# A two-layer gated attention and expert kernel: the opening in another order, and four smaller moves

## What was changed

The list of steps opens with `head_order`: rows 0 to 3 are loaded by two queues (SyncE and ScalarE issue), normalised and turned, and the first half of the queries is made; rows 4 to 7 and the second half move into the `ST` steps of row 0, and the keys and values of row 1 move in between its neighbour's `SN` steps. Splits of `wv` and `wo` come after the keys. ScalarE issues half of the first strips, and strips of the high part go before the low part is there. GpSimd makes constants that are wanted later after the first masked queries; those of the first row of each half of the batch order are made in two halves. `PR` is split in two, and its second part, `PB`, `PM`, `PC` go into the steps of row 1. Eight `SN` heads of the next row, not four, go before the first `ST`, in both layers. The splits `V` of the first experts' weights move from `ST` steps 4 and 7 of rows 6 and 7 to step 11 of row 6 and 3, 6, 9 of row 7. The zeroing of `x_slots` moves from `MT` of the second layer's first row into the first expert stage.

```diff
+def head_order():
+    transposes, keys, values = context(0)
+    rows = [("LX", 0, b) for b in range(4)]
+    return ([("LS", 0, 0), rows[0], ("AW", 0, 0), rows[1], rows[2], ("AW", 0, 1), rows[3], ("Q", 0, 0, 0), ("Q", 0, 0, 1)]
+            + transposes + [("QL",), ("LS", 0, 1)] + keys + [("KL", 0), ("PF", 0), ("AW", 0, 2)] + values
+            + [("PR", 0), ("AW", 0, 3)] + context(1)[0])
...
 def attention_order(layer):
-    order = [("SN", n0, h) for h in range(H)] + [("MT", n0)] + [("SN", n0 + 1, h) for h in range(4)]
+    order = []
+    for h in range(H):
+        order.append(("SN", n0, h))
+        if layer == 0:
+            order += {3: [("KP", 1, 0)], 6: [("KP", 1, 1), ("KL", 1)], 9: context(1)[2]}.get(h, [])
+    order += [("MT", n0)] + [("SN", n0 + 1, h) for h in range(8)]
     for b in range(B):
         n = n0 + b
-        heads = [("SN", n + 1, h) for h in range(4 if b == 0 else 0, H)] if b + 1 < B else []
+        heads = [("SN", n + 1, h) for h in range(8 if b == 0 else 0, H)] if b + 1 < B else []
...
-            if layer == 0 and b >= 6:
-                order += {4: [("V", 2 * b - 12)], 7: [("V", 2 * b - 11)]}.get(u, [])
+            if layer == 0 and b == 6 and u == 11:
+                order.append(("V", 0))
+            if layer == 0 and b == 7:
+                order += {3: [("V", 1)], 6: [("V", 2)], 9: [("V", 3)]}.get(u, [])
...
+            if layer == 0 and b == 0:
+                order += {2: [("XN", 0)], 4: [("LX", 0, 4)], 5: [("LX", 0, 5)], 6: [("LX", 0, 6)], 7: [("LX", 0, 7)],
+                          9: [("Q", 0, 1, 0)], 11: [("Q", 0, 1, 1)]}.get(u, [])
+            if layer == 0 and b == 1:
+                order += {4: [("PR", 1), ("PB", 0)], 7: [("PM", 0)], 11: [("PC", 0)]}.get(u, [])
...
-    prep = [("PB", 0), ("PM", 0), ("PC", 0), ("PF", 0)]
-    order = (norm_order(0) + [("AW", 0, c) for c in range(4)] + query_order(0) + sum(context(0), [])
-             + [("PR", 0)] + prep + sum(context(1), []) + attention_order(0)
+    order = (head_order() + attention_order(0)
...
     def _(sp):
-        sp.dma_start(xres[:], x.rearrange("b s d -> s b d")).then_inc(loaded_x, 16)
-        load_weights(0, w0)
+        sp.dma_start(xres[:, 0:2], x[0:2].rearrange("b s d -> s b d")).then_inc(loaded_x[0], 16)
         load_context(0)
+        sp.dma_start(fnat[:], fside[0, 0]).then_inc(loaded_f, 16)
+        sp.dma_start(xres[:, 4:B], x[4:B].rearrange("b s d -> s b d")).then_inc(loaded_x[1], 16)
...
         def key_strips(n):
+            if n < 2:
+                sp.wait_ge(high_done, high_order[("KP", n, 1)] + 1)
+                store_strip(sp, ks[n], 0, kT[0], slice(0, NK + 1), ks_loaded[n])
+                store_strip(sp, ks[n], 2, kT[0], slice(0, NK + 1), ks_loaded[n], range(2 + 2 * n))
+                return
...
-        sp.wait_ge(w_split, 4)
-        load_weights(1, w1)
         for s in order:
...
+            elif s == ("MT", 0):
+                sp.wait_ge(w_split, 4)
+                for i, name in enumerate(("wq", "wk", "wv", "wo")):
+                    sp.dma_start(w_raw[:, i], w1[name].rearrange("(k p) n -> p k n", p=128)).then_inc(loaded_w[1], 16)
...
-            elif s == ("MT", B):
+            elif s == ("HS", 2, 1):
                 sp.wait_ge(zeros_ready, 1)
                 sp.dma_start(x_slots.rearrange("(r p) d -> p r d", p=128),
...
     def _(pool):
...
         def masked_queries(n):
-            pool.tensor_tensor(
-                qm[n % 3][:].rearrange("p (g h) q -> p g h q", h=2),
...
+            parts = (slice(0, 4), slice(4, 8)) if b == 0 else (slice(0, 8),)
+            for groups in parts:
+                ins = pool.tensor_tensor(
+                    qm[n % 3][:].rearrange("p (g h) q -> p g h q", h=2)[:, groups],
...
             max_rows(n0)
+            if l == 0:
+                later_constants()
...
     # ScalarE
+        act.dma_start(xres[:, 2:4], x[2:4].rearrange("b s d -> s b d")).then_inc(loaded_x[0], 16)
+        load_weights(0)
...
         def norm_root(s):
-            i = s[1]
-            square_root((rs[:, 0], rs[:, 1]))
+            rows = slice(4 * s[2], 4 * s[2] + 4) if len(s) == 3 else slice(0, B)
+            square_root((rs[:, 0, rows], rs[:, 1, rows]))
+            if s == ("LS", 0, 0):
+                load_weights(2)
+        def query_low_strip(s):
+            act.wait_ge(high_done, high_order[("Q", 0, 0, 1)] + 1)
+            store_strip(act, qs, 1, qT[0], slice(0, HALF), qs_loaded, range(2, 4))
+            act.wait_ge(split_done, job[("Q", 0, 0, 1)] + 1)
+            store_strip(act, qs, 2, qT[1], slice(0, HALF), qs_loaded)
+        def key_low_strip(s):
+            n = s[1]
+            if n == 0:
+                act.wait_ge(high_done, high_order[("KP", 0, 1)] + 1)
+                store_strip(act, ks[0], 2, kT[0], slice(0, NK + 1), ks_loaded[0], range(2, 4))
+            act.wait_ge(split_done, job[("KP", n, 1)] + 1)
+            store_strip(act, ks[n], 1, kT[1], slice(0, NK + 1), ks_loaded[n])
```

More of the change, by code:

```diff
@@ L298, in gated_layers @@
     m1.close()
-    loaded_x, loaded_small, out_done = sem("loaded_x"), sem("loaded_small"), sem("out_done")
-    loaded_w = [sem("loaded_w0"), sem("loaded_w1")]
+    loaded_x, loaded_small, out_done = [sem("loaded_x0"), sem("loaded_x1")], sem("loaded_small"), sem("out_done")
+    loaded_f, loaded_gates, late_const = sem("loaded_f"), sem("loaded_gates"), sem("late_const")
+    loaded_w = [[sem(f"loaded_w0{i}") for i in range(4)], sem("loaded_w1")]
     loaded_ctx = [sem("loaded_ctx0"), sem("loaded_ctx1")]
@@ L364, in load_rows, with store_strip @@
         sp.dma_start(xs[:, j % 3], x_slots[128 * j:128 * j + 128]).then_inc(loaded_xs[j % 3], 16)
+    def store_strip(engine, dst, strip, part, cols, loaded, rows=range(4)):
+        for i in rows:
+            engine.dma_start(
+                dst[32 * strip:32 * strip + 32].rearrange("p (rt i) n -> p rt i n", i=4)[:, :, i, :].bitcast(F32),
+                part[32 * i:32 * i + 32, :, cols].bitcast(F32)).then_inc(loaded, 16)
     @block.sync
@@ L402, in _ @@
             sp.dma_start(dst, src).then_inc(loaded_small, 16)
[L403 to L409, removed]
-        def key_strips(n):
+        def key_strips(n):
+            if n < 2:
[3 more added lines that the diff above has]
+                return
             sp.wait_ge(split_done, job[("KP", n, 1)] + 1)
@@ L414, in key_strips @@
                 sp.wait_ge(st_ready, UNITS * (n - 2))
-            store_strips(ks[n % 3], (kT[0], kT[1], kT[0]), slice(0, NK + 1), ks_loaded[n % 3])
+            for strip, part in enumerate((kT[0], kT[1], kT[0])):
+                store_strip(sp, ks[n % 3], strip, part, slice(0, NK + 1), ks_loaded[n % 3])
         def query_strips(l, half):
-            sp.wait_ge(split_done, job[("Q", l, half, 1)] + 1)
-            if l or half:
-                sp.wait_ge(qm_ready, B * l + 4 * half)
-            store_strips(qs, (qT[0], qT[0], qT[1]), slice(half * HALF, half * HALF + HALF), qs_loaded)
-        sp.wait_ge(w_split, 4)
-        load_weights(1, w1)
+            cols = slice(half * HALF, half * HALF + HALF)
+            if l == 0 and half == 0:
+                sp.wait_ge(high_done, high_order[("Q", 0, 0, 1)] + 1)
+                store_strip(sp, qs, 0, qT[0], cols, qs_loaded)
+                store_strip(sp, qs, 1, qT[0], cols, qs_loaded, range(2))
+                return
+            sp.wait_ge(split_done, job[("Q", l, half, 1)] + 1)
+            sp.wait_ge(qm_ready, B * l + 4 * half)
+            for strip, part in enumerate((qT[0], qT[0], qT[1])):
+                store_strip(sp, qs, strip, part, cols, qs_loaded)
         for s in order:
@@ L513, in _ @@
                                  pattern=[[-1, 128]], channel_multiplier=1))
[L514 to L518, removed]
+        pool.memset(trif[:], 1.0).then_inc(first_const, 1)
+        pool.wait_ge(first_const, 1)
+        after(pool.memset(qs[96:SCORE_ROWS].bitcast(F32), 0.0))
+        after(pool.memset(ks[0][96:SCORE_ROWS].bitcast(F32), 1.0))
         for part in cT:
             after(pool.memset(part[:, :, NK:NK + 1].bitcast(F32), 0.0))
-        pool.memset(trif[:], 1.0).then_inc(first_const, 1)
-        pool.wait_ge(first_const, 1)
         for i in range(3):
@@ L529, in _ @@
                                      pattern=[[DH, 2]], channel_multiplier=-1))
[L530 to L536, removed]
@@ L537, in _ @@
-        after(pool.tensor_copy(tri[0][:], trif[:]))
-        for i in range(3):
-            after(pool.memset(vA[i][:], 0.0))
[L540 to L547, removed]
@@ L548, in _, with value_ones @@
-        after(pool.memset(hmask[96:SCORE_ROWS], 0.0))
-        after(pool.memset(qs[96:SCORE_ROWS].bitcast(F32), 0.0))
-        pool.memset(mx[:], 0.0).then_inc(pool_const, 1)
+        after(pool.memset(hmask[96:SCORE_ROWS], 0.0))
+        pool.memset(mx[:], 0.0).then_inc(pads_done, 1)
+        pool.wait_ge(pads_done, 1)
+        def value_ones(i):
+            after(pool.memset(vA[i][:], 0.0))
```

(129 more changed lines are left out.)

43 lines of the change are left out of this document (22 added, 21 removed).

## The program it belongs to

```python
# x (8,100,256), ctx (8,361,256); 16 heads of 16; 8 experts, 2 chosen for each row
x = x + tanh(g_xattn[0]) * L0_xattn(layernorm(x), ctx, fside)      # additive bias fside (100,361)
x = x + tanh(g_ffn[0])   * L0_ffn(layernorm(x))                    # gelu experts of 128, all computed
x = x + tanh(g_xattn[1]) * L1_xattn(layernorm(x), ctx, ctx, mask)  # a mask of keys for each batch row
x = x + tanh(g_ffn[1])   * L1_ffn(layernorm(x))                    # silu experts of 1024, top 2

def L0_xattn(q_in, src, bias):       # L1_xattn is alike, with biases and the mask
    q, k, v = q_in @ wq * 0.25, src @ wk, src @ wv                 # split into 16 heads
    weights = softmax(q @ k.T + bias)
    return (weights @ v) @ wo
```

## Where the time went without the edit

| what | value |
|---|---|
| median of 3 runs | 778.85 us (770.37 to 779.56) |
| profiled execution, its own time | 770.1 us |
| its span in the trace | 768.4 us |
| TensorE matmuls busy | 597.4 us (78%) |
| VectorE busy | 533.1 us (69%) |
| ScalarE busy | 407.5 us (53%) |
| GpSimd busy | 241.7 us (31%) |
| mean granted clock of TensorE | 0.894 |

### Profiler output for the unedited kernel

The page is one execution under the profiler, slowest core; times in us unless marked ns, Lnnn a source line. Parts: engine busy times, 40 slices in busy tenths (PEclk is TensorE's granted clock), DMA queues, the critical chain, the costliest instruction groups (busy, mean ns, idle before and its releaser), DMA issues.

```text
span 768.4 us, 15018 instructions
## 1 busy us (share of the span) xinstructions
PE 597.4 (78%) x4723; PEld 497.6 (65%) x4723; DVE 533.1 (69%) x1397; ACT 407.5 (53%) x720; POOL 241.7 (31%) x450
## 2 busy tenths in 40 slices
PE   1647888898679895658999996202799999999993
PEld 0535777777468783536777775101588888888883
DVE  5466577777437777355777772551799999999981
ACT  1321777777664532215555555120877777777860
POOL 8222235555346000442264424363011111110111
PEclk9966999999659997859999999555999999999998
DMA  5342345336000020464553220154964542633112
GB/s 139 101 116 59 81 117 125 81 80 160 27 1 1 21 59 0 113 176 102 119 124 87 70 58 2 46 168 144 329 179 132 162 111 34 191 123 88 24 16 56
DMA packets 56641, 73.42 MB, mean 96 GB/s; under 512 B 8474, under 2 KB 51334, under 8 KB 56550
## 3 DMA queue, kind: packets, MB, share of 16 engines
q1 hardware_dynamic: 51638, 67.98, 31.8%
q0 software_dynamic: 4928, 4.49, 3.8%
HBM read 79.38 MB, written 8.72 MB: 115 GB/s over the span
## 4 chain that ended last, share of the span: by engine, by line
PE 56%; DVE 14%; issue 9%; ACT 6%; DMA 5%; POOL 5%; SPq 4%; DVEq 0%; ACTq 0%; POOLq 0%
PE bank L676 39%; DVE junk L1257 4%; SPq L407 3%; PE bank L789 3%; PE bank L913 2%; PE bank L766 2%; PE bank L802 2%; POOL x_slots L648 2%; PE bank L922 2%; ACT pT L1034 2%; DMA e_raw<-in_L_ffn_w_dram 1%; DMA qm<-nm 1%; PE bank L718 1%; DMA xres<-in_x_dram 1%; PE bank L811 1%
## 5 line engine op out<-in xcount | busy, mean ns | idle before, releaser
L1422 DVE TENSOR_TENSOR e_lo<-e_raw,e_hi 128x1024 fp32r<-128x1024 f32 x120 | 142.8, 1217 | 17.5 <-ACT e_hi L1085 17.5
L1085 ACT ACTIVATE e_hi<-e_raw 128x1024 fp32r<-128x1024 f32 x120 | 122.9, 1058 | 22.1 <-DMA e_raw<-in_L_ffn_W_dram 19.5
L766 PE MATMUL bank<-ks,qm 98*100 98x362 f32 x256 | 89.1, 398 | 17.1 <-DVE mx L1257 11.5
L656 POOL DMA_INDIRECT sums<-yo,goal x20 | 31.1, 1555 | 201.1 <-DVE yo L1495 168.1
L789 PE MATMUL bank<-qm,ks 98*128 98x200 f32 (+1 forms) x384 | 82.3, 301 | 13.8 <-DMA qm<-nm 8.5
L789 PEld LDWEIGHTS bank<-qm,ks 98*128 98x128 f32 (+1 forms) x384 | 62.7, 198 | 20.9 <-issue 13.5
L1257 DVE CUSTOM_DVE_ANT_0 junk<-bank,mrow 100x361 f32<-100x361 f32 x128 | 61.3, 529 | 21.3 <-PE bank L766 17.8
L1039 ACT ACTIVATE pT<-bank,maskT 128x400 f32<-128x400 f32 (+1 forms) x96 | 56.2, 594 | 35.3 <-PE bank L789 33.5
L676 PE MATMUL bank<-e_hi,xst_hi 128*128 128x512 f32 x160 | 67.6, 422 | 5.4 <-DVE e_lo L1422 4.7
L676 PE MATMUL bank<-e_hi,h_hi 128*128 128x256 f32 (+1 forms) x224 | 65.9, 294 | 5.3 <-DVE xres L1399 1.9
L1257 DVE CUSTOM_DVE_ANT_0 junk<-bank,fnat 100x361 f32<-100x361 f32 x128 | 61.0, 528 | 12.5 <-PE bank L766 12.5
(11 more groups left out here) (267 smaller groups left out, 1457.1 us busy)
## 6 DMA issues: line engine op xcount, KB each, us to landing
e_raw<-in_L_ffn_W_dram SPq DMA_DIRECT2D x120, 512.0 KB
ks<-k_hi SPq DMA_DIRECT2D x128, 90.5 KB, 2.2
ks<-k_lo SPq DMA_DIRECT2D x64, 90.5 KB, 2.2
cnat<-in_ctx_dram SPq DMA_DIRECT2D x16, 256.0 KB, 2.8
qs<-q_hi SPq DMA_DIRECT2D x32, 100.0 KB, 2.2
x_slots<-w_raw SPq DMA_DIRECT2D x1, 2580.0 KB, 11.2
xs<-x_slots SPq DMA_DIRECT2D x20, 129.0 KB, 2.9
cnat<-in_ctx_dram SPq DMA_DIRECT2D x16, 105.0 KB, 2.7
```

Of the source, the lines that this page charges most:

```text
L656: pool.indirect_dma_start(out=sums, in_=yo[:, j % 2], in_offset=None, out_offset=bass.IndirectOffsetOnAxis(ap=goal[:, j % 4], axis=0), com ...
L766: pe.matmul(bank[2 + x_ % 3][0:S, 0:NK + 1], qm[n % 3][:, h, :], ks[n % 3][:, h // 2, :], start=True, stop=True).then_inc(sn_ready, 1)
L1085: act.activation(e1[j % 2][0][:, c], e1_raw[:, c], ACT.Copy).then_inc(r_high, 1)
L1422: dve.tensor_tensor(e1[j % 2][1][:, c], e1_raw[:, c], e1[j % 2][0][:, c].bitcast(F32), ALU.subtract)\
```

## Expected

The prediction took the kernel as a chain of stages, with nothing full in the opening, where steps wait for one another. Gains of 12 + 4 + 5 = 21 us, from a time between profiled execution and median, gave 754 us, range 740 to 768.

## Timing with the edit

Run time went down by 3.0%.

The changed kernel takes 751.41 us (median; 749.41 to 754.15) against 774.75 us before (770.37 to 779.56); the ratio is 0.970 with a 95% interval of 0.9615 to 0.9784. It is 23 us faster by these medians (17 to 30 by the interval); the four times of the kernel before lie far apart, and on the two chips of the experiments it took 771.22 and 771.63 us.

A forecast was written before the change was run, and what follows sets the result against it.

The forecast's parts named there:

- 12 from the opening: Opening of the first layer: starting 22 us earlier, less 10 us of moved work, gains about 12 us.
- 4 from the experts' weights: Row 6: ScalarE and TensorE stand until the experts' weights land; the later split should save about 4 us.
- 5 from the zeroing: Second layer's maxima: their transfer lands behind the zeroing, 6.70 against 1.66 us; moving the zeroing saves 5 us.
- The first scores come at about 40 us, 22 us earlier: Opening: TensorE's first score matmul, at 62.57 us before, was estimated at about 40 us, 22 us earlier.
- Strips from two queues help: Opening: sending strips from two queues was counted among the moves that bring the first scores 22 us earlier.
- ScalarE's own transfer issues keep the gain from being more: Opening: ScalarE's DMA issues hold up its copies and limit the 22 us; no separate size given.
- About 10 us of moved work come back: Rows 0 and 1: about 3 us in the first maxima, some 5 in row 0's steps, perhaps 2 in row 1.
- VectorE sets the pace of the maxima: First maxima: VectorE sets their pace, so row 1's keys and values lengthen them by about 3 us.
- eight heads ahead fill part of the wait: Wait for the maxima: eight heads computed ahead fill part of it; no separate size given.
- The rival, a stretched first row at a low clock: First keys hardly earlier, moved work stretching rows 0 and 1 at low clock: about 785 us; slower by over 2%, chance 0.04.

## Afterwards

### Why the prediction was right

The forecast was 754 us, in 740 to 768, as a sum of 21 us: 12 from the opening, 4 from the experts' weights, 5 from the zeroing. Measured were 751.41 us and a gain of 23 us. All three gains were there, but that the sum came so near is partly luck, since errors cancel: by the end of row 1 the opening had given 9.7 us and not 12, the wait for the weights was worth 5 to 7 us and not 4, some 2 us came from a step that the sum left out, and other rows took some back.

**The main cause is the opening's new order of work, the largest single part.** Put into the kernel by itself (with the mask row and the masked queries' halves, but without the other three parts) it took 10.8 us off 771.22 us (5.6 to 15.9), of which some 2 us are the mask row's and the halves'; the three other parts together took 8.5 us off (4.3 to 12.6). The whole took 23 us. By these times alone the opening's lead over the next part, the late weight splits (7.1 us, 4.6 to 9.5), is not resolved; in the traces it is 9.7 us by the end of row 1 against 5 to 7. Before, TensorE's first score matmul came at 62.57 us and the first softmax scores at 74.96 us; after, at 37.16 and 62.17 us. Row 0's steps end at 82.41 us in the changed kernel and at 82.65 with the opening alone, against 93.06 to 96.83 in the four traces with the old opening. Which of the opening's moves (the halved load of x, the halved norms and queries, the constants that went to row 1) gives how much was not run one by one.

- *The first scores come at about 40 us, 22 us earlier.* They came at 37.16 us, 25.4 us earlier. But this was the wrong mark: VectorE, which takes its steps in order, took up the first of them at 44.47 us, only 18.65 us earlier than before, 3.4 us less than the 22.
- *Strips from two queues help; ScalarE's own transfer issues keep the gain from being more.* The first half failed: with all first loads and strips issued by SyncE alone, row 0 ended at 80.21 us in place of 82.41, and the time was 752.73 us, not told apart from 751.41. The second half held, but was small: six issues in a row kept ScalarE's next operation waiting for 3.89 us, and without them row 0 ended 2.2 us earlier. What held the opening up more was left out: small constants made by VectorE between the first scores and the first maxima, two of them held up beside a GpSimd operation. With them and the split of the last weight moved behind the maxima, these started at 37.72 us, and row 0 ended at 76.08 us, 6.3 us earlier.
- *About 10 us of moved work come back.* The mechanism was right, the shares were not. The first maxima with row 1's keys and values among them took 5.3 us more than before (44.47 to the end at about 57.1, against 63.12 to about 70.5; 3 were allowed), the wait up to the first softmax scores 0.6 us more, row 0's steps 2.1 us more (5 were allowed) and row 1's 0.9 us (2 allowed): 8.9 us. That VectorE sets the pace of the maxima held only before (busy for 7.34 of 7.38 us); after, it was busy for 9.48 of 12.63 us and stood for the keys and values between. Row 0's 2.1 us hide a shift: four of its score products had moved ahead of it. With four heads ahead as before, in the kernel with the opening alone, row 0 took 21.62 us, 3.5 more, for 3.9 us more of TensorE's busy time (20.15 against 16.23): nearly in full, as forecast, but of less work than 5 us. In row 1 two of the constants took 0.33 and 0.15 us, where they had taken 2.49 and 2.83 us in the old opening beside GpSimd's masked queries, so moved work can come back at a fraction. Row 1 ended 9.7 us earlier in all (18.65 less 8.9), where 12 were forecast.
- *The wait for the experts' weights costs 4 us.* The mechanism was right, the size somewhat small: with only the weight splits moved later the kernel took 7.1 us less (4.6 to 9.5; ratio 0.9908), and row 6 lasted 16.19 us in place of 23.26 (21.56 and 20.87 in two other kernels that kept the wait). The term was set from TensorE's missing busy time in that row, though the row could simply be set beside its neighbours: rows of 18.4 us before it, with more work in them.
- *The zeroing holds the second layer's maxima up by 5 us.* Shown: with only the zeroing moved the transfer of the maxima took 1.61 us in place of 6.70, and the kernel 3.5 us less (0.8 to 6.4). That eight heads ahead fill part of the wait is not borne out as a gain: from the end of row 7 to the end of row 8 the kernel took 129.56 us with the zeroing moved, the late splits and eight heads, 128.01 us with the zeroing moved alone.
- *Not in the sum:* in the kernel before the second layer's first scores waited for all of the first masked queries, and their maxima for the mask row, made after them; the change makes these queries in halves and the mask row first. The first maxima then started 2.05 us after the start of the masked queries in place of 4.21: some 2 us.
- *The rival, a stretched first row at a low clock,* did not come about in the changed kernel: the granted clock of row 0 was 0.88 after and 0.87 before, that of row 1 1.00 in both. In two other kernels with the new opening (with the opening alone, and with SyncE as the only issuer) row 1 did last 21.8 us at 0.84, against 19.15 at 1.00. Later, the changed kernel's profiled execution lost something to the clock: row 9 lasted 22.14 us at 0.85, against 19.35 at 1.00 in the kernel before, and row 15 14.20 us at 0.64, against 10.91 at 1.00, with equal numbers of matmuls (186 and 138 in both). In the traces of the eight kernels row 9 lasted 22.0 to 22.1 us in three of the four with the new opening, 20.16 in the fourth, and 18.29 to 20.96 in the four with the old; rows 14 and 15 together 26.0 to 29.1 us with the new and 24.3 to 27.7 with the old. Whether the new order makes such losses likelier stays open, with one trace of each kernel.

### What to carry to other kernels

Judge a reordered opening by the engine that consumes the first product, not by the first product: here scores came 7 us before VectorE, in program order, had done with constants and a weight split that nobody needed yet. A step that waits for a transfer belongs, on an engine that works in order, behind the work that doesn't need it, and a bulk transfer without a deadline belongs in a stage where no small transfer is awaited: two such moves, each alone, gave 7.1 and 3.5 us. A second issuing engine can cost as much as it brings when it has other work: here ScalarE's operations stood 3.89 us behind its own issues, and the times with one issuer and with two could not be told apart.

### What the runs showed of the hardware

VectorE operations of next to no size can last as long as a GpSimd operation beside them. In the kernel with one queue a product of 8x1 elements took 2.80 us, from 35.77 to 38.57 us, while GpSimd's masked queries ran from 35.71 to 38.56 us; its neighbours of the same size took 0.14 to 0.15 us. In the changed kernel `sqj` and `cw` took 2.24 and 2.69 us beside GpSimd, 0.41 and 0.34 us where they were made later. The kernel before had lost as much in the same way, in its chain of waits: its masked queries ran from 41.13 to 46.92 us, and a conversion of 100x8 numbers beside them took 2.83 us, in the changed kernel 0.15 us in row 1.

```profile
41.13 5.79 POOL L557 TENSOR_TENSOR qm<-qs,hmask 98x1600 fp32r<-98x1600 f32 x2 [15.49 <-DMA qs<-q_lo]
41.69 2.49 DVE L1162 TENSOR_SCALAR mnat<-mnat_i 8x361 f32<-8x361 int32 x1
44.11 2.83 DVE L1163 CAST iota<-iota_i 100x8 f32<-100x8 int32 x1
```

By the Trainium skill, "SBUF — State Buffer", section "Who interferes with whom", VectorE and GpSimd share one pair of ports as an exclusive lock, taken by VectorE's operations with two inputs in SBUF (against a GpSimd operation that reads) and by copies and scalar operations in a two-port mode; the loser waits for the whole instruction. The traces agree, with the numbers above; and in the kernel with one queue `sqj`, which has two inputs, took 0.40 us at 34.67 us beside a GpSimd memset (33.12 to 35.63 us), which only writes.

With the first loads and strips issued by one engine instead of two nothing was lost in sum: statistics of x at 5.07 against 4.97 us, row 0's end at 80.21 against 82.41 us. The Trainium skill, "DMA: Bandwidth & Descriptors", section "Issuing engines are not separate DMA queues", says that several issuing engines save only the issue time; the two runs agree.

A transfer of 6.2 KB, issued by GpSimd, took 6.70, 6.66 and 7.27 us to land behind the zeroing of 2,580 KB that SyncE had issued (the kernel before, with the late splits alone, with the opening alone), and 1.61 us without it.

The same instructions of row 0 lasted differently in three traces whose opening was the old one, as the granted clock did (columns as in the windows above); the kernel before, the zeroing alone, the late splits alone:

```profile
74.96:93.06 18.10, 16.23 (x170) 13.91 (x171) 9.44 (x33) 13.50 (x30) 3.69 (x4) 0.87 0.34 85
```

```profile
75.66:95.23 19.57, 17.14 (x170) 14.75 (x171) 9.45 (x33) 13.48 (x29) 3.69 (x4) 0.82 0.31 79
```

```profile
75.35:96.83 21.48, 19.66 (x170) 17.04 (x171) 9.45 (x33) 13.49 (x30) 3.69 (x4) 0.69 0.29 72
```

All three have 170 matmuls and come out of a wait in which the clock was at its lower level, 1.2 GHz (0.50 in the 4.5 us before). TensorE's return to the upper level, 2.4 GHz, came at different times: from 80 to 82 us the granted clock was 1.00, 1.00 and 0.50. In the third kernel it also fell again, to 0.59 from 90.00 us to the row's end. That alone is 3.4 us of spread in one row, as much as the smaller parts of this change are worth, so that a part of 3 us is read from its own stage in the trace and from many runs, not from one time.
